# New places in the order of two stages: VectorE's sums, ScalarE's exponentials and the second norm in layer 3, and the work between the score parts in layer 2's attention

**Profiler page.** How to read it: one execution, slowest core, us unless ns; L and a number is a source line. 1 busy time by engine, 2 the same in 40 slices (tenths; PEclk the granted TensorE clock), 3 DMA queues, 4 the chain that set the end, 5 groups by cost and what they waited for, 6 DMA issues and landing times. The chain is left out here.

```text
span 3422.7 us, 46451 instructions
## 1 busy us (share of the span) xinstructions
PE 3014.3 (88%) x14629; PEld 1825.3 (53%) x14629; DVE 2115.2 (62%) x6568; ACT 1392.7 (41%) x3126; POOL 1392.4 (41%) x981
## 2 busy tenths in 40 slices
PE   7858995999699997999999998789999658888898
PEld 4427773666355554455454544565666435555553
DVE  4659998996454424466666654522223468888787
ACT  4425664544266661344443443222332333333331
POOL 1436100556154440122222212143006598898883
PEclk9879997999799998999999998899999879999999
DMA  5576553332300001000000000322223200000000
GB/s 182 178 266 216 180 154 112 114 114 80 127 1 1 1 1 44 7 19 1 19 20 19 19 13 13 133 75 76 90 85 96 71 0 7 7 7 7 7 7 13
DMA packets 138092, 221.08 MB, mean 65 GB/s; under 512 B 12800, under 2 KB 106240, under 8 KB 137088
## 3 DMA queue, kind: packets, MB, share of 16 engines
q1 hardware_dynamic: 99040, 146.92, 12.9%
q0 software_dynamic: 18432, 50.36, 4.6%
q10 hardware_dynamic: 20384, 20.84, 1.8%
HBM read 107.45 MB, written 110.62 MB: 64 GB/s over the span
## 5 line engine op out<-in xcount | busy, mean ns | idle before, releaser
L2228 POOL TENSOR_SCALAR_AFFINE_SELECT a_probs<-a_probs 128x512 f32<-128x512 f32 x128 | 79.9, 636 | 547.1 <-ACT a_probs L2505 547.1
L3609 POOL TENSOR_TENSOR c_prod<-c_att,c_v 128x2048 f32<-128x2048 f32 x64 | 287.3, 4534 | 28.8 <-DVE c_att L3669 28.8
L2316 DVE CUSTOM_DVE_ANT_0 a_ps_s<-a_ps_s,a_hide_row,a_fmax 128x384 f32<-128x384 f32 (+3 forms) x512 | 247.8, 555 | 78.4 <-PE a_ps_s L2020 78.2
L3609 POOL TENSOR_TENSOR c_prod<-c_q,c_k 128x2048 f32<-128x2048 f32 x64 | 286.5, 4510 | 15.6 <-ACT c_k L4020 13.3
L1521 POOL TENSOR_TENSOR a_probs<-a_probs,a_causal 128x512 f32<-128x512 f32 (+1 forms) x96 | 157.6, 1650 | 203.5 <-ACT a_probs L1750 203.5
L1750 ACT ACTIVATE a_probs<-a_ps_s 128x512 f32<-128x512 f32 (+1 forms) x384 | 171.0, 536 | 112.3 <-PE a_ps_s L1390 112.2
L3443 PE MATMUL c_side<-c_w_e,c_h2T 128*128 128x512 f32 x448 | 202.8, 608 | 4.1 <-DVEq L3816 4.1
L2505 ACT ACTIVATE a_probs<-a_ps_s 128x512 f32<-128x512 f32 (+1 forms) x384 | 171.2, 535 | 76.4 <-PE a_ps_s L2042 75.8
L703 PE MATMUL p_side<-p_w_expert,p_sortedT 128*128 x636 | 171.5, 393 | 0.0
L2893 POOL DMA_INDIRECT b_rows<-y_scratch,b_slot_int x64 | 63.4, 991 | 239.0 <-issue 239.0
L3669 DVE TENSOR_REDUCE c_att<-c_prod 128x128 f32<-128x2048 f32 x64 | 143.3, 2278 | 19.8 <-POOL c_prod L3609 18.0
(11 more groups left out here) (508 smaller groups left out, 7338.8 us busy)
## 6 DMA issues: line engine op xcount, KB each, us to landing
p_sorted_in<-sorted_scratch SPq DMA_DIRECT2D x39, 512.0 KB, 5.4
y_scratch<-p_y_out SPq DMA_DIRECT2D x39, 512.0 KB
sorted_scratch<-all_zero ACTq DMA_DIRECT2D x1, 12160.0 KB, 57.7
sorted_scratch<-all_zero SPq DMA_DIRECT2D x1, 9088.0 KB, 30.0
b_sorted_in<-sorted_scratch SPq DMA_DIRECT2D x17, 512.0 KB, 4.5
y_scratch<-b_y_out SPq DMA_DIRECT2D x17, 512.0 KB, 3.2
sorted_scratch<-all_zero ACTq DMA_DIRECT2D x1, 8192.0 KB, 32.6
all_x_res<-x SPq DMA_DIRECT2D x8, 512.0 KB, 5.0
```

Source lines behind the costliest of these rows:

```text
L2316: last = nc.vector.tensor_tensor_reduce(out=there, in0=there, in1=hide_row[:, (TT - 1 - t) * P:], scale=HD ** -0.5, scalar=fmax[i % 2][:, ...
L3609: nc.gpsimd.tensor_tensor(out, left[:, heads].broadcast_to([P, HALF, HEADS, HD]), right.broadcast_to([P, HALF, HEADS, HD]), ALU.mult).then ...
```

**Old kernel.**

| | us |
|---|---|
| median of 3 runs | 3423.69 |
| lowest and highest | 3420.44, 3424.45 |
| profiled execution, its time | 3424.42 |
| its span | 3422.7 |
| TensorE busy | 3014.3 (88%) |
| VectorE busy | 2115.2 (62%) |
| ScalarE busy | 1392.7 (41%) |
| GpSimd busy | 1392.4 (41%) |

**Reference program.**

```python
qkvf = h @ W_qkvf.T
attn = jnp.einsum('bhtd,bhsd->bhts', q, k) * hs ** (-0.5)
...
future_attention = jnp.einsum('bhtd,bhtfd->bhtf', q, k_future)
...
sm = jax.nn.softmax(full_attn, axis=-1)
...
new_x = (causal_x + future_x).transpose(0, 2, 1, 3).reshape(B, T, D)
return new_x @ W_proj.T
```

```python
h = _rmsnorm(x, gamma1)
q = (h @ Wq + bq).reshape(b, t, H, HD)
kv = ((h @ Wdown + bdown) @ Wup + bup).reshape(b, t, H, 2 * HD)
k, v = jnp.split(kv, 2, axis=-1)
att = jnp.einsum('bthd,btgd->bthg', q, k) / np.sqrt(HD).astype(np.float32)
att = jax.nn.softmax(att, axis=-1)
out = jnp.einsum('bthg,btgd->bthd', att, v).reshape(b, t, D)
x = x + (out @ Wo + bo)
h2 = _rmsnorm(x, gamma2)
gate = jax.nn.softmax(h2 @ Wg + bg, axis=-1)
combined = jnp.einsum('btd,edf,bte->btf', h2, We, gate)
```

**Change tried.** In layer 2's attention the second score part is computed before the pieces that stood ahead of it: in slot 0 before the first half of the values, in slots 1 to 3 before the keys. `norm_c` moves on VectorE from the end of slot 2 to behind slot 3's maxima. In layer 3 the second norm of batch `i-1` moves on GpSimd from before the A*V products to behind those of the first tile; VectorE sums the third Q*K tile before it adds x1, and sums the fourth and subtracts the second half's maxima before `diagonals` and `add_attention`; ScalarE takes the causal attention's exponentials before x1's rows, and the second half of the heads' exponentials before it copies h2's columns. No instruction is added or removed.

```diff
--- before.py
+++ after.py
@@ -2062,8 +2062,8 @@
                 score(i, 0, 0)
                 if before:
                     attend(i - 1, 3)
+                score(i, 0, 1)
                 values(i, 0)
-                score(i, 0, 1)
                 values(i, 1)
                 score(i, 0, 2)
                 if after:
@@ -2085,9 +2085,9 @@
             def slot1(i, before, after):
                 score(i, 1, 0)
                 attend(i, 0)
+                score(i, 1, 1)
                 if after:
                     keys(i + 1, 0)
-                score(i, 1, 1)
                 if before:
                     pe.wait_ge(future_step, ONE + 2 * i)
                 future_values(i, 0)
@@ -2112,9 +2112,9 @@
             def slot2(i, before, after):
                 score(i, 2, 0)
                 attend(i, 1)
+                score(i, 2, 1)
                 if after:
                     keys(i + 1, 1)
-                score(i, 2, 1)
                 if before:
                     turn_y(i - 1)
                 future_values(i, 2)
@@ -2137,9 +2137,9 @@
             def slot3(i, after):
                 score(i, 3, 0)
                 attend(i, 2)
+                score(i, 3, 1)
                 if after:
                     keys(i + 1, 2)
-                score(i, 3, 1)
                 future_values(i, 4)
                 score(i, 3, 2)
                 future_values(i, 5)
@@ -2394,13 +2394,13 @@
                     norm_b(i + 2)
                 if after:
                     future_logits(i + 1, 5, 6)
-                if i + 2 < B:
-                    norm_c(i + 2)
 
             def slot3(i, after):
                 maxima(i, 3, 0)
                 maxima(i, 3, 1)
                 maxima(i, 3, 2)
+                if i + 2 < B:
+                    norm_c(i + 2)
                 future_shift(i)
                 if after:
                     future_logits(i + 1, 7)
@@ -3622,15 +3622,15 @@
                     products(QK, i, t)
                     if t == 2 and i + 2 < B:
                         shifts(i + 2)
-                if i:
-                    rms(i - 1, 1)
-                else:
+                if i == 0:
                     rms(1, 0)
                 for t in range(TT):
                     pool.wait_ge(heads_exped, ONE + 2 * i + t // 2 + 1)
                     if t % 2 == 0:
                         pool.wait_ge(*side.when_freed("hv", i, t // 2))
                     products(AV, i, t)
+                    if t == 0 and i:
+                        rms(i - 1, 1)
                 if i + 2 < B:
                     rms(i + 2, 0)
             for half in range(2):
@@ -3840,13 +3840,13 @@
                 subtract_max(i, 0)
                 convolve(i)
                 maxima(i)
+                sum_heads(QK, i, 2)
                 if i:
                     add_x1(i - 1)
-                sum_heads(QK, i, 2)
+                sum_heads(QK, i, 3)
+                subtract_max(i, 1)
                 diagonals(i)
                 add_attention(i)
-                sum_heads(QK, i, 3)
-                subtract_max(i, 1)
                 if i:
                     gate_logits(i - 1)
                 if i == LAST:
@@ -4143,17 +4143,17 @@
                     rows_normalised(1)
                     squares_of(xn[1], 0, 1, (xn_ready, ONE + 2))
                 exp_heads(i, 0)
+                exps(i)
                 if i:
                     x1_rows(i - 1)
-                exps(i)
                 attention_columns(i)
                 if i + 1 < B:
                     h1_rows(i + 1)
                 if i:
                     h2_rows(i - 1)
+                exp_heads(i, 1)
+                if i:
                     h2_columns(i - 1)
-                exp_heads(i, 1)
-                if i:
                     gate_exps(i - 1)
                 if i + 2 < B:
                     rows_normalised(i + 2)
```

More of the change, by code:

```diff
@@ L4153, in _ @@
                     h2_rows(i - 1)
-                    h2_columns(i - 1)
                 exp_heads(i, 1)
                 if i:
+                    h2_columns(i - 1)
                     gate_exps(i - 1)
```

**Forecast.** TensorE was taken to bound layer 2's attention, TensorE and GpSimd together layer 3. From 3424.4 us, 32 for layer 2 and 38 for layer 3 left 3354.4; with median correction and 2 us allowance 3356, range 3340 to 3386.

**After the run.** Faster: a run takes 0.62% less time than it did.

The changed kernel takes 3400.2 us (median of 4 runs, 3399.3 to 3404.6) beside 3422.1 us of the kernel before: ratio 0.9938, 95% interval 0.9925 to 0.995. It is faster by 0.6%, 21 us by the ratio; the forecast was 3356 us and its range ended at 3386. Two thirds of the forecast gain are missing.

What follows compares the result with a forecast made beforehand.

Steps and rivals of the forecast that it cites:

- What bounds it: Layer 2's attention: busy TensorE, whose score matmuls wait for VectorE's maxima; layer 3: TensorE and GpSimd, waiting for each other.
- the part 2 waits: Layer 2, second part of score (256 columns): its excess over 0.71 us goes, 1.57 us twice and 0.75 twice a block.
- Added: 0.05 us each in slots 1 and 2, 0.1 in slot 3, 0.75 in slot 0: Layer 2: new waits in part 1 of score, now right behind attend; 0.95 us a block taken off the 5.4 won.
- VectorE begins early enough: Layer 2, slots 1 and 2: VectorE's maxima of part 0 start in time, so part 1 waits only 0.05 us each.
- rival B: Layer 2's waits only change places if VectorE begins part 0 over 1.5 us late; layer 2 gives 8, 3378 us; chance 0.09.
- The first block: Layer 2's first block loses 0.5 us in slot 0, which has no attend, and wins 4.5 in its other slots: 4.
- `norm_c`: Layer 2, slot 3: left in front of the maxima, these moments on VectorE would cost 1.8 us; moved behind, nothing.
- the walk's order: Layer 3, one batch stepped through from the end of the `hk` matmuls: next such end at 78.3 us, 5.6 gained.
- The walk takes rows at full clock: Layer 3: caveat that the new 1.3 us wait might keep part of the clock loss; at 2 us a batch, 12 worse.
- GpSimd's 3.2 and 3.6 us stops go: Layer 3: GpSimd no longer stops before the second norm (3.22 us) and in the A*V products (3.63 us).
- batch 1: Layer 3: this batch is bound by GpSimd, which stops 6.4 us; TensorE's chain gives back some, so 4 us gained.
- A: Layer 3: the second norm becomes the wait, h2 ready 3 to 4 us later; some 15 us gained, 3379 us; chance 0.11.

Runs made afterwards that it cites:

- three-matmul filler: Three redundant 256-column matmuls on TensorE in layer 2's slot 0, between attend and part 1 of score, added to the changed kernel: 3389.3 us, ratio 0.9912.
- filler runs: Redundant 512-column matmuls in layer 3: three before h2's turn in the changed kernel, 3394.3 us; three before attend, two before logits in the norm-between-products kernel, 3387.4 us.

**Why the prediction was wrong.**

**What bounds it, and the part 2 waits: right.** Part 2 takes 0.71 us in every slot of the inner blocks; the removed 5.4 us a block are gone.

**"Added: 0.05 us each in slots 1 and 2, 0.1 in slot 3, 0.75 in slot 0": wrong; measured 0.91 three times and 1.67.** That is 4.4 us for 0.95. The failed step is "VectorE begins early enough": I compared the pass (2.7 us) with what TensorE has to do, and left out that VectorE starts 1.44 us behind TensorE's first matmul (it is still summing future logits, and free it would start 1.25 us behind) and that TensorE's group ends 1.1 us behind VectorE's last readout. In slot 0 the lateness was in the sum (2.2 us), but of the hand-over only 0.3 of the 1.1 us: the 0.75 of the sum and the missing 0.8 make nearly all of the 1.67. The row for it stood in front of me: 1.95 us for part 1 in slot 3, with VectorE late by `norm_c`: 3.2 us late, 2.8 of pass and 1.1 of hand-over stand against a cover of 4.5 + 1.9 there, which is its excess of 0.8. From the same step came rival B's limit of 1.5 us: at 1.44 the wait was there already.

**The clock in layer 2: not in the sum.** 5.4 - 4.4 leaves 1.0 us a block (measured 1.27), 7.6 in six. The falls take 8.4 us in five blocks, where they took 4.5 in two before; 3.7 us are left where I had forecast 27. I had read "granted clock 1.00" as a property of the block; it was that of one block. The three-matmul filler shows that the fall behind slot 0's wait can be had back.

**The first block: forecast 4 us won, measured 0.6 lost** (98.8 and 99.4 us). Its slot 0 is 3.0 us longer, where the sum had 0.5: part 1 takes 3.63 us.

**`norm_c`: right to the term** (1.78 for 1.8 us in slot 3). In the inner blocks most of it was not earned: without the move the clock had given 6.7 of 8.9 us back.

**Layer 3, the walk's order: right.** Each start up to the logits is met to 0.2 us, h2's new stop is 1.27 us (forecast 1.3), and the last batch gave 5.3 of 6 us.

**"The walk takes rows at full clock": wrong, 3.4 us in an inner batch.** I named it and priced it (2 us a batch, 12 in all) and left it outside the sum; it is nearly all of the 3.7 us between the forecast 78.3 and the 82.0. The rows show logits and experts 0 to 3 at 12.4 us for 9.0 behind the stops of 1.62, 1.27 and 1.02 us, at a granted clock of 0.50 to 0.73. The Trainium skill (TensorE: Matmul & The Clock Gate, "What's actually happening") calls the throttled state the default, released by activity; the filler runs agree, with clock and experts' time restored by work whose result nobody reads. Nor did the old stop of 2.96 us lower the clock in every batch, as I had taken from the earlier trace rows: the down projection behind it took 2.99, 2.38, 1.96, 2.95 and 1.96 us in five batches in a row, so there was less clock to win back than one row said.

**"GpSimd's 3.2 and 3.6 us stops go": right, and the first of them was worth nothing** (what the second was worth by itself no run tells). GpSimd waits for VectorE's sums, 6.1 us in the changed kernel; I had put 1 us. Whether GpSimd stops early for the squares (4.0 us) or later for VectorE (3.0 us), the batch takes 78.9 us. I took a stop of a co-bounding engine as time on the path without asking for what it would wait next. This made the norm's move look free, and it is what costs the 1.27 us stop and part of the fall (82.0 against 78.9 us). For batch 1 the same: 1.1 of the forecast 4 us, and 7.2 with the norm early.

**The rivals.** The numbers of A (layer 3 gives 15 us; it gave 17) and B (layer 2 gives 8; it gave 3) came together. B's mechanism is what happened, at 1.44 us and not at more than 1.5, and the clock took the rest. A's is not: h2 was ready when the walk said, not 3 to 4 us later, and what was lost was clock. That A's number fits is luck. I had given each a time as if the other half would keep its gain. The halves are independent, as the runs of each alone show, so a case with both belonged into the range: 3424 - 8 - 15 = 3401.

**What stays open.** Why the clock falls in some batches or blocks and not in others with the same order and the same stops, and so what it takes besides a wait. Why the stages ahead of layer 2 end up to 7 us apart in profiles of kernels that are alike there. Whether the sums' new order alone, with exponentials and norm as before, would give more: not run.

**What to carry to other kernels.**

A hand-over between engines costs at both ends: count from the producer's first instruction to the consumer's start and from its last result to the waiting group's end, and compare that sum with the cover, not the bare pass. Before a stop of an engine is booked as gain, ask what it waits for next; a stop that only lets another engine catch up costs nothing. And where TensorE is the bound, a wait shortened to one or two microseconds is not yet harmless: a granted clock that falls behind it took 1.7 us here, as much as the longest of these waits, and a redundant matmul no longer than the wait bought it back in slot 0. Measure the filler in the trace before trusting its length: twice it was too long here and gave nothing.

**What the hardware showed that I had not expected.**

The granted clock falls behind waits that lie inside a group counted as busy: in slot 0 TensorE was busy 3.00 of 3.00 us by the trace, had worked through part 1 in 2.84 us for 1.17, and the next six us were granted 0.70 and 0.73. A fall costs about 1.7 us (8.81 for 7.11 us, 25.20 for 23.52; 1.2 us in slot 0 with its old order), twice that where three stops stand in a row. The same wait does not always bring one. And redundant matmuls on the busiest engine, three a block, took 8.4 us off layer 2.
